# Expert routing for four batches at once before a top-32 search, experts two slots later, stage unrolled

## The diff under test

The routing of the second layer (moments, normalised input, logits, two best, mask, counts, gates) leaves the steps. It is done for batches 0 to 3 in the tail of the attention before and for batches 4 to 7 at the begin of the stage, each set in shared instructions where that is possible; the running count `seen` becomes matmuls over the masks of all earlier batches. The experts move by two slots: a step runs experts 4 to 7 of batch b+1 in slots 0 and 1 and experts 0 to 3 of batch b+2 in slots 2 and 3. The moments of the next batch are now taken in slot 2 of the search, and the transpose, product and copy of its queries stand in slot 3, behind the slot's experts. The loop is written out (`straight`). The core of the diff:

```diff
+        def straight(step, lead, lag, first=0):
+
+            for b in range(first, B + lag):
+                step(b, b % 2, lambda k: 0 <= b + k < B)
...
+        def pair_of(b, g):
+
+            return (b + 1, g + 2, 1) if g < 2 else (b + 2, g - 2, 2)
+
+        def pair_before(b, g):
+
+            return (b + 1, g + 1, 1) if g < 3 else (b + 2, 0, 2)
 
...
-                        if g == 1 and has(3):
-                            pool.wait_ge(s["m_var"], of(mo, "m_var", b + 3))
-                            pool.tensor_tensor(m_rstd[:, :], m_ve[:, :], minus_half[:, :], ALU.pow).then_inc(s["m_rstd"], 1)
+                        bp, pair, kp = pair_of(b, g)
+                        bq, last, kq = pair_before(b, g)
+                        if g == 2 and has(kq):
+                            add_expert(bq, 2 * last + 1)
                         b1, g1, k1 = slot(b, g, 1)
                         if has(k1):
                             shift(b1, g1)
+                        if g == 2 and has(1):
+                            scale_of(at, b + 1, 1 - p)
                         if g == 3 and has(1):
                             split(at, b + 1, 1 - p)
-                            if isinstance(b, int) and b < 0:
+                            if b < 0:
                                 pool.wait_ge(v_ready, 4)
                             bring_values(at, b + 1, 1 - p)
                         if has(k1):
                             select(b1, g1)
-                        if g == 0 and has(1):
-                            add_expert(b + 1, 1 - p, E - 1)
-                        if g == 0 and has(2):
-
-                            hold(pool, s["m_xn"], of(mo, "m_xn", b + 2))
+                        if g != 2 and has(kq):
+                            add_expert(bq, 2 * last + 1)
+                        if g == 2 and has(2):
+
+                            pool.wait_ge(m_xn_ready, b + 3)
                             pool.tensor_tensor(xb_of(b + 2), xb_of(b + 2), bias_row[:, :], ALU.add).then_inc(s["xm"], 1)
-                        if g > 0 and has(2):
-                            add_expert(b + 2, p, 2 * g - 1)
-                        if has(2):
-                            add_expert(b + 2, p, 2 * g)
-                        if g == 1 and has(1):
-                            scale_of(at, b + 1, 1 - p)
-
+                        if has(kp):
+                            add_expert(bp, 2 * pair)
+
...
+            def route_turn(half):
+                pe.wait_ge(m_xn_ready, HB * (half + 1))
+                if half:
+                    pe.wait_ge(m_gates_ready, half)
+                for j in range(HB):
+                    ins = pe.transpose(A_BANK[:, P * j:P * (j + 1)], m_xn[:, HB * half + j, :], ident[:, :])
+                ins.then_inc(m_xnT_ps, 1)
+
+            def route_logits(half):
+                pe.wait_ge(m_xnT_ready, half + 1)
+                for j in range(HB):
+                    ins = pe.matmul(A_BANK[:, E * j:E * (j + 1)], m_xnT[:, HB * half + j, :], wr[:, 0, :],
+                                    start=True, stop=True)
+                ins.then_inc(r_logits, 1)
+
+            def route_count(half):
+                pe.wait_ge(r_mask_ready, half + 1)
+                b0, b1 = HB * half, HB * (half + 1)
+                count = A_BANK[:, 64:64 + HB * E].rearrange("p (b e) -> p b e", e=E)
+                pe.matmul(count, before_b[:, :], r_mask_b[:, b0:b1, :], start=True, stop=False)
+                for b in range(b1 - 1):
+                    first = max(b + 1, b0)
+                    ins = pe.matmul(count[:, first - b0:HB, :], ones_b[:, :],
+                                    r_mask_b[:, b:b + 1, :].to_broadcast([P, b1 - first, E]), start=False,
+                                    stop=(b == b1 - 2))
+                ins.then_inc(r_count, 1)
 
...
-                        if g == 3 and has(3):
-
-                            pe.wait_ge(s["lmax"], of(mo, "lmax", b + 3))
-                            if has(1):
-
-                                pe.wait_ge(s["qb"], of(at, "qb", b + 1))
-                            pe.matmul(A_BANK[:, 64:64 + E], before_b[:, :], mask_b[:, 1 - p, :], start=True, stop=False)
-                            pe.matmul(A_BANK[:, 64:64 + E], ones_b[:, :], seen_b[:, 1 - p, :], start=False,
-                                      stop=True).then_inc(s["cnt_ps"], 1)
+                        bp, pair, kp = pair_of(b, g)
+                        bq, last, kq = pair_before(b, g)
...
-                        if has(2):
-                            inner(b + 2, p, 2 * g)
-                        if g == 0 and has(1):
-                            outer(b + 1, E - 1)
-                        if g > 0 and has(2):
-                            outer(b + 2, 2 * g - 1)
-                        if g == 1 and has(3):
-                            pe.wait_ge(s["m_xn"], of(mo, "m_xn", b + 3))
-                            if b is not None and not (isinstance(b, int) and b == -LEAD):
-
-                                pe.wait_ge(s["cnt"], of(mo, "cnt", b + 2))
-                            pe.transpose(A_BANK[:, 0:P], m_xn[:, :], ident[:, :]).then_inc(s["m_xnT_ps"], 1)
-                        if g == 2 and has(1):
+                        if has(kp):
+                            inner(bp, 2 * pair)
+                        if has(kq):
+                            outer(bq, 2 * last + 1)
+                        if (b, g) == (-2, 3):
+                            route_logits(1)
+                        if has(kp):
+                            inner(bp, 2 * pair + 1)
+                            outer(bp, 2 * pair)
+                        if (b, g) == (-2, 2):
+                            route_turn(1)
+                        if (b, g) == (-1, 0):
+                            route_count(1)
+                        if g == 3 and has(1):
                             pe.wait_ge(s["xn"], of(at, "xn", b + 1))
-                            if has(3):
-
-                                pe.wait_ge(s["lg"], of(mo, "lg", b + 3))
+                            if b < 0:
+                                pe.wait_ge(m_gates_ready, 2)
+                            pe.wait_ge(s["qb"], of(at, "qb", b + 1, 0))
                             pe.transpose(A_BANK[:, 0:P], xn[:, 1 - p, :], ident[:, :]).then_inc(s["xnT_ps"], 1)
-                        if has(2):
-                            inner(b + 2, p, 2 * g + 1)
-                            outer(b + 2, 2 * g)
-                        if g == 1 and has(3):
-                            pe.wait_ge(s["m_xnT"], of(mo, "m_xnT", b + 3))
-                            pe.matmul(A_BANK[:, 0:E], m_xnT[:, 1 - p, :], wr[:, 0, :], start=True,
-                                      stop=True).then_inc(s["lg_ps"], 1)
-                        if g == 2 and has(1):
                             pe.wait_ge(s["xnT"], of(at, "xnT", b + 1))
...
+            def route_copy(half):
+                act.wait_ge(m_xnT_ps, half + 1)
+                act.copy(m_xnT[:, HB * half:HB * (half + 1), :].rearrange("p b t -> p (b t)"), A_BANK[:, :])\
+                   .then_inc(m_xnT_ready, 1)
+
+            def route_exponents(half):
+                act.wait_ge(r_less, half + 1)
+                act.activation(r_exp[:, HB * half:HB * (half + 1), :], r_exp[:, HB * half:HB * (half + 1), :], ACT.Exp)\
+                   .then_inc(r_exp_ready, 1)
+
...
-                        if g == 3 and has(3):
-                            hold(act, s["cnt_ps"], of(mo, "cnt_ps", b + 3))
-                            act.copy(cnt_sb[:, :], A_BANK[:, 64:64 + E]).then_inc(s["cnt"], 1)
-                            hold(act, s["lmax"], of(mo, "lmax", b + 3))
-                            act.activation(el[:, 1 - p, :], lrow[:, 1 - p, 0:E], ACT.Exp, bias=nlm[:, 1 - p, :],
-                                           accum_out=esum[:, 1 - p, :]).then_inc(s["lexp"], 1)
+                        bp, pair, kp = pair_of(b, g)
+                        bq, last, kq = pair_before(b, g)
+                        if (b, g) == (-1, 0):
+                            route_exponents(1)
+                        if g == 2 and has(kq):
+                            weigh(bq, 2 * last + 1)
                         b1, g1, k1 = slot(b, g, 1)
                         if has(k1):
                             flat = p_sb[:, g1, :, :].rearrange("p j k -> p (j k)")
@@ -1449,28 +1480,21 @@
                             flat = sel[:, g1 % 2, :, :].rearrange("p j k -> p (j k)")
                             act.wait_ge(s["sd"], of(at, "sd", b1, 2 * g1 + 2))
                             act.activation(flat, flat, ACT.Exp, scale=C).then_inc(s["ex"], 1)
-                        if has(2):
-                            gelu(b + 2, 2 * g)
-                        if g == 0 and has(1):
-                            weigh(b + 1, 1 - p, E - 1)
-                        if g > 0 and has(2):
-                            weigh(b + 2, p, 2 * g - 1)
```

(170 more changed lines are left out.)

105 lines of the change are left out of this document (24 added, 81 removed).

## What the kernel has to compute

```python
def _L1_ffn_ref(x, w_router, w1, w2, bias):
    # router logits on the normalised x; softmax; the two best of 8 experts;
    # a token counts only among the first 256 of its expert, in order of tokens;
    # y = sum over the chosen experts of gate * (gelu(x @ w1[e]) @ w2[e]); + bias
    ...

def _L2_xattn_ref(x, knowledge_embeddings, Wq, bq, Wk, bk, Wv, bv, Wo, bo):
    ...
    scores = jnp.einsum('bhsd,bhnd->bhsn', Q, K) / SCALE
    topk_scores, topk_indices = jax.lax.top_k(scores, 32)
    sparse_weights = jax.nn.softmax(topk_scores, axis=-1)
    ...

x = x + _L1_ffn_ref(_layernorm(x), L1_ffn_w_router, L1_ffn_w1, L1_ffn_w2, L1_ffn_bias)
x = x + _L2_xattn_ref(_layernorm(x), ctx_1024, ...)
```

## Baseline

| what | value |
|---|---|
| measured time, median of 3 | 908.28 us (904.64 to 908.92) |
| profiled execution, own time / span | 903.19 us / 901.2 us |
| busy PE / DVE / ACT / POOL | 658.0 / 641.9 / 576.6 / 359.1 us |
| last routing operation of the stage before (L1818, batch 0) | 277.08 us |
| first search instruction of steps 0, 1, 2 | 302.17, 336.45, 371.50 us |
| last search instruction begins | 577.7 us |
| DVE, routing of one batch in step 0: 16 instructions, sum of durations | 3.93 us |
| one split of the queries on POOL (L537 and L540, 364.07 to 366.46) | 2.39 us |
| one addition of an expert on POOL (L559), mean | 0.455 us |

### Profiler output for the unedited kernel

How to read it: one execution, slowest core, us unless ns; L and a number is a source line. 1 busy time by engine, 2 the same in 40 slices (tenths; PEclk the granted TensorE clock), 3 DMA queues, 4 the chain that set the end, 5 groups by cost and what they waited for, 6 DMA issues and landing times.

```text
span 901.2 us, 18828 instructions
## 1 busy us (share of the span) xinstructions
PE 658.0 (73%) x5176; PEld 548.9 (61%) x5179; DVE 641.9 (71%) x2671; ACT 576.6 (64%) x1311; POOL 359.1 (40%) x421
## 2 busy tenths in 40 slices
PE   5377855579989677676766644373399889999998
PEld 5255533456668566565655522163398666799998
DVE  2988899558852699998999999959732678433332
ACT  2767746678865678876878833222055698777875
POOL 5433235747742465654656644428200433000000
PEclk9679975569999889978899955565599899999999
DMA  5260000000031000000000020000006000000000
GB/s 128 14 187 1 1 0 1 0 1 1 1 74 22 1 1 2 1 2 1 1 1 1 7 78 11 1 1 0 1 1 186 2 2 1 1 4 7 3 6 7
DMA packets 33034, 17.15 MB, mean 19 GB/s; under 512 B 11781, under 2 KB 29757, under 8 KB 32957
## 3 DMA queue, kind: packets, MB, share of 16 engines
q1 hardware_dynamic: 32957, 16.26, 7.4%
HBM read 13.63 MB, written 0.52 MB: 16 GB/s over the span
## 4 chain that ended last, share of the span: by engine, by line
PE 42%; DVE 31%; issue 11%; ACT 10%; POOL 3%; SPq 1%; DVEq 1%; ACTq 0%; DMA 0%; POOLq 0%
DVE sb_shared L1964 9%; PE bank L1070 7%; PE bank L1078 6%; DVE sb_v L1957 6%; PE bank L915 3%; PE bank L783 3%; PE bank L794 3%; PE bank L897 2%; PE bank L730 2%; DVE sb_shared L2111 2%; DVE sb_ec L2109 2%; PE bank L1145 2%; PE bank L718 2%; ACT sb_k_st L1273 2%; PE bank L692 1%
## 5 line engine op out<-in xcount | busy, mean ns | idle before, releaser
L1964 DVE MATCH_REPLACE8 sb_shared<-sb_v,sb_shared 128x128 f32<-128x128 f32 x512 | 135.3, 275 | 0.1
L1957 DVE MAX8 sb_v<-sb_shared 128x8 f32<-128x128 f32 x512 | 110.3, 277 | 14.5 <-ACT sb_shared L1424 8.9
L512 POOL TENSOR_TENSOR sb_rstd<-sb_ve,sb_minus_half 128x1 f32<-128x1 f32 x48 | 26.6, 554 | 208.9 <-DVE sb_ve L1667 198.6
L915 PE MATMUL bank<-sb_w,sb_hT 128*128 128x128 f32 x512 | 74.2, 291 | 32.7 <-ACT sb_id_rep L1433 32.7
L915 PEld LDWEIGHTS bank<-sb_w,sb_hT 128*128 128x128 f32 x512 | 67.0, 204 | 36.6 <-ACT sb_hT L1416 36.4
L1531 ACT ACTIVATE sb_k_part<-bank,sb_b_col 128x128 f32<-128x128 f32 x256 | 70.7, 383 | 27.7 <-PE bank L1070 27.6
L1828 DVE TENSOR_REDUCE sb_mx<-bank 128x4 f32<-128x512 f32 x96 | 65.6, 684 | 30.8 <-PE bank L730 30.5
L897 PE MATMUL bank<-sb_xr,sb_w 128*128 128x128 f32 x512 | 76.3, 297 | 0.7 <-DVE sb_x_res L1873 0.7
L2060 DVE SCALAR_TENSOR_TENSOR sb_x_res<-bank,sb_gates,sb_x_res 128x128 f32 (+1 forms) x64 | 22.5, 351 | 69.7 <-PE bank L1078 69.6
L897 PEld LDWEIGHTS bank<-sb_xr,sb_w 128*128 128x128 f32 x512 | 68.6, 208 | 5.8 <-issue 5.7
L1070 PE MATMUL bank<-sb_xnT,sb_w 128*128 128x128 f32 x512 | 70.3, 282 | 0.0
(11 more groups left out here) (301 smaller groups left out, 1681.7 us busy)
## 6 DMA issues: line engine op xcount, KB each, us to landing
sb_w<-in_L_ffn_w SPq DMA_DIRECT2D x16, 256.0 KB, 5.3
sb_w<-in_L_ffn_W SPq DMA_DIRECT2D x16, 256.0 KB, 5.1
sb_k_st<-sb_k_part SPq DMA_DIRECT2D x32, 64.0 KB
sb_w<-in_L_ffn_W_down SPq DMA_DIRECT2D x2, 456.0 KB
sb_w<-in_L_ffn_W_up SPq DMA_DIRECT2D x1, 682.0 KB
sb_ctx_tok<-in_ctx SPq DMA_DIRECT2D x1, 512.0 KB, 4.1
sb_x_res<-in_x SPq DMA_DIRECT2D x1, 512.0 KB, 5.4
out<-sb_x_res SPq DMA_DIRECT2D x8, 64.0 KB, 1.6
```

The source lines that it names most:

```text
L915: ins = pe.matmul(Y_BANK[1][:, 0:D], hT[:, e % 2, c, :], w2[:, e, c, :], start=(c == 0), stop=(c == NC - 1))
L1957: found[j] = own.mark(dve.max(v8[:, r, j, rnd, :], src[:, r, j, :]))
L1964: taken[j] = own.mark(dve.match_replace(sel[:, r, j, :], v8[:, r, j, rnd, :], src[:, r, j, :], TAKEN))
```

## Timing with the edit

Run time went up by 7.0%.

The changed kernel takes 970.75 us (median of 4 runs, 966.9 to 973.75) against 906.46 us: a ratio of 1.0703, 95% interval 1.0676 to 1.0729. The profiled execution took 966.9 us, its span is 965.2 us, 64.0 us more than before.

A forecast was written before the change was run, and what follows sets the result against it. It took VectorE's search and the slot-to-slot loop as nearly level bounds. Steps growing from about 35.7 to 39 to 43 us add 20 to 44 us over six, less some 4 us of lead-in: 930 us, range 904 to 952.

The forecast's parts named there:

- search and loop are nearly level: In the stage: VectorE's search of 8.3 us against 8.1 us for the slot-to-slot loop, so VectorE savings pay only if the loop grows no longer.
- The next shift after slot 3: GpSimd's shift following slot 3, where the queries come behind the last weighing: begins near 377 instead of 370.4 us.
- Expert 7 ahead of the shift: Opening of slot 2: expert 7's outer product ends 3.3 us after a shift could have begun; weighing and addition follow, moments wait.
- Old step: A step with experts in the kernel before, about 35.7 us, predicted to become 39 to 43 us.
- query work in slot 2: Making the next batch's queries, which leaves slot 2 for slot 3: slot 2 loses 2 us.
- 3.93 us of routing: Routing durations removed from VectorE in each of five steps, at most 20 us in all.
- VectorE's lead of one group: VectorE's search runs a group ahead, which might let queries and expert 7 fit under the search.
- the lead-in: Experts ahead of the first search: four of sixteen go, taking off some 4 us.
- The strongest way to be faster: Queries and expert 7 fit under the search, routing and back edges come off: about 885 us; chance of faster 0.17.
- its 7 us: The stage loop's back edge, one piece of 2.8 us, removed by writing the loop out: perhaps 7 us in all.

## Afterwards

### Why the prediction was right in direction and far too small

**Main cause.** The change made the loop longer that four engines run once for each group of the search, in two places, and the search could not hide it. In slot 3 the queries of the next batch stand behind the slot's experts: from one shift to the next it takes 15.3 us there instead of 8.3. In slot 2 the last expert of the next batch (expert 7) is finished ahead of the shift, GpSimd's first work on a searched group, and VectorE's moments of that batch wait for it too; this makes the slot in front of it 13.2 us long instead of 8.5. With the queries alone moved to the head of slot 3, the changed kernel fell from 970.75 to 935.54 us; with expert 7 put back behind the exponentials and the moments that need it taken one slot later, to 932.79 us; with all experts and queries in their old slots, but routing ahead and stage written out, it takes 898.55 us. The move of the experts by two slots was not run without these two changes of order; the two corrections give back 35.2 and 38.0 us, taking everything back 72.2, which leaves nothing clear of the two for it if they add up.

**What was right.** The prediction said that search and loop are nearly level, that taking work off VectorE pays only if the loop grows no longer, and that both new orders lengthen it. All three hold. With the old kernel's loop written out and nothing else, the chain that ended last lies to 84% on VectorE's search (360 to 450 us); with the routing off VectorE as well and the experts in their old slots, only to 48%, so the loop takes over. Steps 0 to 5 take 205.6 us in the first and 201.6 us in the second: up to 19.7 us of routing brought 4.0 us there, and the times are 899.26 and 898.55 us. The terms were nearly right as well. The next shift after slot 3 was put 6.6 us later; measured, slot 3 grew by 6.3 us on average over steps 0 to 5. Expert 7 ahead of the shift was put at 3.3 us with weighing and addition behind it, 4.1 us in all; measured 4.6 us.

**The step that failed: adding the terms up to a step.** Old step 35.7 us (35.5 from shift to shift), plus 6.6, plus 4.1, less 2.0 us of query work in slot 2, is 44.4 us. The prediction wrote 39 to 43 us and does not say what takes off the rest. Two things in its text could: the 3.93 us of routing that leave VectorE (40.5 us would be left), and VectorE's lead of one group. Measured: steps 0 to 5 take 44.6 us on average (267.8 us in all, against 212.8 us before), so neither took anything off, and these six steps cost 55 us and not 20 to 44. Routing taken off VectorE and its lead hide nothing here, because VectorE is itself held by the loop: it waited 45.8 us for the output product of slot 3, 23.1 us for the last expert before it could take the moments, and 30.3 us for scores, against 0.6, 0 and 14.5 us before.

**Two smaller terms.** The experts were moved by two slots, so a seventh step holds experts too; from step 6's first shift to the end of the search it took 61.4 us instead of 54.9, 6.5 us that the prediction left out. And the lead-in was put 4 us shorter, since 12 experts stand ahead of the first search instead of 16. From the first expert to the first search it is indeed 7.0 us less, but behind the routing of four batches the first expert starts at 271.53 instead of 261.86 us, and the first shift came 2.3 us later. How much of this is the routing stays open: with the loop alone written out the first expert started at 265.36 us, 3.5 us later than before with the same code ahead of it. 54.9, 6.5 and 2.3 us are together 63.7 of the 64.0 us by which the span grew.

**The strongest way to be faster** was that queries and expert 7 fit under the search, with 885 us. They do not fit. Even with experts and queries back in their old slots the time is 898.55 us and not 885, because the routing ahead adds nothing to it. The written-out loop does give its 7 us: alone it takes the kernel from 906.5 to 899.26 us.

**Why order counts so much.** GpSimd's select could have started at 381.80 us, when the exponentials were done, but it stands behind the split of the queries in GpSimd's program and started at 391.44. The Trainium skill, page "PSUM — Partial Sum Buffer", section "Engine vs sequencer instructions", says that the queues of ScalarE, VectorE and GpSimd are strictly first in, first out. The trace agrees: 9.6 us of ready work waited behind a split that was waiting itself.

### What to carry to other kernels

Where an engine with the most work shares a loop with three others, write the loop's length slot by slot from one recurring instruction to the next, and add what a change puts into it at full price: here a lead of one group hid nothing of a delay that came back in each step. Work that is late in a slot, or that waits on another engine, must not stand in an in-order queue ahead of the instruction that lets the next slot begin. Writing out a short hardware loop was the one part that paid here.

### What was not expected of the hardware

TensorE's busy time grew from 658.0 to 691.9 us for four matmuls fewer (5172 against 5176), with the mean granted clock at 0.805 instead of 0.852. In slot 3 TensorE stood idle for 3.69 us, until the split was done; then the granted clock was 0.50 from 392 to 396 us, the lower level (1.2 GHz), and the next inner product of 8 matmuls took 2.08 us, where it takes 1.06 to 1.16 at the upper one (2.4 GHz, granted 1.00 from 384 to 388 us). This can set the time. With the queries moved to the head of slot 3, their product took 1.16 us in two steps (granted clock 1.00) and 2.08 us in four (0.50), and the slot took 10.34 us in the two and 11.25 or 11.26 in the four: the difference came through in full. The order brought the waits, and the lower clock after them has a share in the loss that no run separates.

Each slot switches ScalarE's table twice. A switch took 1.28 us for the load, and the gelu began 0.02 us after it; from the end of the exponentials (381.80) to the gelu (383.12) it is 1.32 us. The Trainium skill, page "ScalarE: Activation LUTs", section "What ACT_TABLE_LOAD costs", gives about 2.66 us for a switch, 1.38 us of it a drain. This trace shows the load and no drain of that length, and the measurement decides.

The chain of waits named 4.0 to 4.9 us in each step "issue" while TensorE and ScalarE were busy with work that GpSimd needed; the row is a question to the timeline, not an answer.
